# Attention stage of a recommendation tower: two of four attends of a chunk's second heads placed between projection tiles of the next chunk

**Profile.** The page is one execution under the profiler, slowest core; times in us unless marked ns, Lnnn a source line. Parts: engine busy times, 40 slices in busy tenths (PEclk is TensorE's granted clock), DMA queues, the critical chain, the costliest instruction groups (busy, mean ns, idle before and its releaser), DMA issues. The chain is left out here.

```text
span 3073.3 us, 41624 instructions
## 1 busy us (share of the span) xinstructions
PE 2927.1 (95%) x14816; PEld 2376.7 (77%) x14816; DVE 1454.6 (47%) x1617; ACT 1030.0 (34%) x1315; POOL 801.7 (26%) x338
## 2 busy tenths in 40 slices
PE   8999999999999999999799999999889999979998
PEld 7888788787888878788588888888767877835666
DVE  2125644312114545521244444455557777787970
ACT  3122523323112342421323333344335445412433
POOL 4444444344444444444340000000111011000000
PEclk9999999999999999999899999999989999999999
DMA  4333344544322234445533233332443653576310
GB/s 152 97 95 96 93 128 148 179 138 143 101 96 96 89 103 142 138 137 150 192 84 93 79 91 93 109 106 87 159 158 141 236 185 135 211 296 250 148 48 1
DMA packets 236951, 401.16 MB, mean 131 GB/s; under 512 B 16833, under 2 KB 150977, under 8 KB 227138
## 3 DMA queue, kind: packets, MB, share of 16 engines
q1 hardware_dynamic: 234690, 394.17, 39.3%
q10 hardware_dynamic: 1152, 5.77, 0.6%
q0 software_dynamic: 1024, 0.07, 0.1%
HBM read 289.84 MB, written 110.10 MB: 130 GB/s over the span
## 5 line engine op out<-in xcount | busy, mean ns | idle before, releaser
L208 POOL TENSOR_TENSOR w_lo<-raw,w_hi 128x1024 fp32r<-128x1024 f32 x264 | 656.4, 2486 | 824.5 <-ACT w_hi L224 824.5
L418 PE MATMUL acc<-act_hi,w_hi 128*128 128x512 f32 x1600 | 627.4, 392 | 30.0 <-DVE act_lo L380 13.7
L420 PE MATMUL acc<-act_hi,w_lo 128*128 128x512 f32 x1600 | 624.1, 390 | 0.0
L419 PE MATMUL acc<-act_lo,w_hi 128*128 128x512 f32 x1600 | 624.0, 390 | 0.0
L224 ACT ACTIVATE w_hi<-raw 128x1024 fp32r<-128x1024 f32 x264 | 279.5, 1059 | 911.7 <-PE acc L420 899.6
L418 PEld LDWEIGHTS acc<-act_hi,w_hi 128*128 128x128 f32 x1600 | 301.4, 188 | 98.8 <-issue 16.6
L419 PEld LDWEIGHTS acc<-act_lo,w_hi 128*128 128x128 f32 x1600 | 301.5, 188 | 63.2 <-issue 1.0
L420 PEld LDWEIGHTS acc<-act_hi,w_lo 128*128 128x128 f32 x1600 | 301.4, 188 | 62.8
L910 PE MATMUL proj<-s_hi,wt_hi 128*128 128x512 f32 x512 | 205.5, 401 | 19.5 <-DMA s_lo<-s_scratch 15.5
L328 DVE TENSOR_SCALAR stage<-acc,bias 128x512 fp32r<-128x512 f32 x64 | 47.8, 746 | 366.3 <-PE acc L420 365.8
L661 POOL TENSOR_TENSOR pt<-w_t,mask 128x2048 f32<-128x2048 f32 x16 | 60.4, 3773 | 577.2 <-DVE w_t L861 577.1
(11 more groups left out here) (205 smaller groups left out, 4965.3 us busy)
## 6 DMA issues: line engine op xcount, KB each, us to landing
raw<-in_enc_w SPq DMA_DIRECT2D x264, 512.0 KB, 3.5
s_scratch<-stage SPq DMA_DIRECT2D x128, 256.0 KB, 4.4
s_hi<-s_scratch SPq DMA_DIRECT2D x16, 1024.0 KB, 4.8
s_lo<-s_scratch SPq DMA_DIRECT2D x16, 1024.0 KB, 6.8
o_scratch<-o_out SPq DMA_DIRECT2D x128, 128.0 KB, 2.4
o_scratch<-o_low SPq DMA_DIRECT2D x128, 128.0 KB, 2.4
head_o_hi<-o_scratch SPq DMA_DIRECT2D x16, 1024.0 KB, 8.4
head_o_lo<-o_scratch SPq DMA_DIRECT2D x16, 1024.0 KB, 10.4
```

What stands on the lines that cost most here:

```text
L208: pool.tensor_tensor(dst, raw[:, u, :], hi.bitcast(F32), ALU.subtract).then_inc(lo_done, 1)
L418: pe.matmul(acc[u][:, :], wh, hi[:, kk, :], start=kk == 0, stop=False)
L419: pe.matmul(acc[u][:, :], wh, lo[:, kk, :], start=False, stop=False)
L420: last = pe.matmul(acc[u][:, :], wl, hi[:, kk, :], start=False, stop=kk == KT - 1)
```

**Old kernel.**

- median of three: 3076.24 us
- the profiled execution, time: 3075.17 us
- its span in the profile: 3073.3 us
- mean granted clock of TensorE, share of full speed: 0.985
- TensorE busy (matmul): 2927.1 us, 95% of the span
- VectorE busy: 1454.6 us, 47%
- ScalarE busy: 1030.0 us, 34%
- GpSimd busy: 801.7 us, 26%
- start of the first and last attend in the span: 1589.7 us, 2224.8 us

**Reference program.**

```python
def heads(t):                       # Bsz 1024, N 4 tokens, H 8 heads, HD 64
    return t.reshape(Bsz, N, H, HD).transpose(0, 2, 1, 3)
qr = heads(sr @ Wq_r.T + bq_r)      # and qi, kr, ki, vr, vi in the same way
ar = einsum('bhnd,bhmd->bhnm', qr, kr) + einsum('bhnd,bhmd->bhnm', qi, ki)
ai = einsum('bhnd,bhmd->bhnm', qi, kr) - einsum('bhnd,bhmd->bhnm', qr, ki)
mag = sqrt(ar ** 2 + ai ** 2 + 1e-08) * HD ** (-0.5)
w = softmax(mag, axis=-1)
out_r = einsum('bhnm,bhmd->bhnd', w, vr)   # "attend"; out_i the same with vi
```

**Patch.** In the seven bodies of the loop, attends 0 and 1 of the second heads of chunk c stand behind tiles 5 and 6 of `qk(c + 1, 0)`, and the two steps that take their results out stand at the same places on ScalarE and VectorE. Attends 2 and 3 stay behind tile 7. The body of the last chunk keeps its order.

```diff
--- before.py
+++ after.py
@@ -718,7 +718,7 @@
                     row = kind // 2 * HD
                     act.activation(to(ks[row:row + HD, h]), src, ACT.Identity, bias=b).then_inc(even_out, 1)
 
-            def qk(c, hh, n=None):
+            def qk(c, hh, n=None, attended=None):
 
                 if n is not None:
                     act.wait_ge(mag2_set, n + 1)
@@ -728,6 +728,8 @@
                     take_even(c, hh, i)
                     if i == 1 and n is not None:
                         exponent(n)
+                    if attended is not None and i in (5, 6):
+                        take_o(attended, 1, i - 5)
 
             def exponent(n):
                 act.wait_ge(less_top, n + 1)
@@ -745,7 +747,7 @@
                 for g in range(G):
                     take_o(c, 0, g)
                 if not last:
-                    qk(c + 1, 0, 2 * c + 1)
+                    qk(c + 1, 0, 2 * c + 1, attended=c)
                 else:
                     high_wo(0)
                     act.wait_ge(mag2_set, 2 * c + 2)
@@ -753,7 +755,7 @@
                                    bias=tiny[:, 0:1]).then_inc(mag_set, 1)
                     exponent(2 * c + 1)
                     high_wo(1)
-                for g in range(G):
+                for g in range(0 if last else 2, G):
                     take_o(c, 1, g)
 
             for i in range(8):
@@ -870,6 +872,8 @@
                             normalize(n)
                         if i == 3:
                             keep_turned(n)
+                    if attended is not None and i in (5, 6):
+                        take_o_low(attended, 1, i - 5)
 
             def body(c, last):
                 for i in range(8):
@@ -993,6 +997,8 @@
                             turn_magnitudes(n)
                         if i == 3:
                             turn_probabilities(n)
+                    if attended is not None and i in (5, 6):
+                        attend(attended, 1, i - 5)
 
             def body(c, last):
                 for i in range(8):
```

**Predicted.** TensorE was taken to bound the kernel. A wait of 1.43 us less about 0.25 us for returns gave 1.2 us a body, times seven 8.4 us, so 3067.8 us was predicted, between 3064.5 and 3072.0 us.

**Effect.** The edit hardly moved the run time (-0.45%).

The changed kernel takes 3061.42 us (median of five executions, 3060.70 to 3064.55), the kernel before, taken beside it, 3076.24 us (five, 3074.86 to 3079.67). The ratio is 0.9955, with a 95% interval of 0.9943 to 0.9967: faster by 14.8 us (0.45%), where 8.4 us were forecast. The executions of one kernel scatter by 4 to 5 us here, so the medians alone can't say what a part of the change is worth; the traces can.

The account below looks back on a forecast made before the run.

Parts of the forecast that it names:

- the wait for the remainder of attend 0: In each loop body, TensorE waits ahead of attends 2 and 3 for VectorE's remainder; the change removes this, 1.43 us.
- the spread weights are ready in time: Ahead of the moved attend 0, GpSimd ends the weights at 1962.06, before the attend needs them.
- the copies stay off the path: Between attends 0 and 2, copy and remainder of about 1.1 us each fit; if not, about 3082 us.
- no later stage gives the gain back: Behind the attention's loop, no stage has a reason to return any of the 8.4 us.
- The distance from attend 0 to attend 2: In the changed loop body, attend 0 runs about 6.4 us ahead: two tiles of twelve 0.23 us steps, and attend 1.
- the size of the wait: Per loop body, 3.32 us between the starts of the two attend groups less 1.89 us to the next projection: 1.43 us.
- the returns to a projection: On TensorE, two added switches from an attend back to a projection tile cost 0.1 to 0.2 us each, about 0.25 together.

**Why the prediction was wrong: the wait was read too small and the returns too dear.**

**What the change gains.** Before, TensorE ran attend 0 and 1 and then stood idle until ScalarE had copied attend 0 out of its PSUM bank and VectorE had formed the remainder, since attends 2 and 3 write the same two banks. With attend 0 moved ahead of the seventh of the eight projection tiles and attend 1 ahead of the eighth, these tiles run while the banks are emptied. That is the main cause, and the loop shows it: seven bodies took 577.35 us before and 565.35 us after, in two separate traces of the changed kernel, 12.0 us less. It is shown from two sides. A third bank in the old order, with nothing moved, took 6.5 us off the loop and gave 3070.15 us; with the new order the third bank changed the loop by 0.02 us. And with only one of the two attends ahead of the last tile, the idle time merely moved from attend 2 to attend 3 and the kernel took 3075.43 us, ratio 1.000 (0.9991 to 1.001).

**The mechanism that the prediction gave is borne out.** It said that the wait for the remainder of attend 0 is removed, that the spread weights are ready in time (they are, 1.1 us ahead), that the copies stay off the path, and that no later stage gives the gain back. Each of these is in the trace. VectorE waits for TensorE's next tile behind both moved remainders (0.55 and 0.18 us in one body), not TensorE for it. The distance from attend 0 to attend 2 was put at 6.4 us, which leaves out attend 0 itself; from start to start it is 7.25 us (1956.06 to 1963.31), so there is more room than was said.

**The failed step: the size of the wait.** The prediction took 1.43 us per body, as 3.32 us from attend 0 to attend 2 less the 1.89 us from attend 2 to the next projection. But those 1.89 us weren't free of waiting. The trace before showed it, in the 2.14 us of the second group of sixteen matmuls against 1.95 us of the first. In the changed kernel, without a wait, the same group and its return take 1.70 us (1963.31 to 1965.01). So the two pairs need 3.40 us, took 5.21 us (1968.59 to 1973.80), and 1.81 us were lost to waiting: 1.62 us ahead of attend 2 and 0.19 us inside the second group. The single rows split the 0.19 us in about two halves. Attend 2's second matmul starts 0.21 us behind its first (1971.91 to 1972.12), where the others of an attend are 0.11 us apart; the kernel with one attend ahead of the last tile has the same longer step behind its wait (1971.84 to 1972.06). And attend 3's first weights are loaded 0.21 us behind the ones before (1972.68 to 1972.89) where the regular step is 0.11 us, just after VectorE ended the remainder of attend 1 at 1972.83: a second, short wait. The unit that was subtracted held these losses, and so the error counted twice: once in the 0.19 us left out, once in the 0.19 us taken off the wait ahead of attend 2.

**The second failed term: the returns to a projection.** The prediction took off 0.25 us a body for two more of them. The two tiles and four attends take 8.95 us in the changed kernel; two undisturbed tiles of 2.72 us are 5.44 us and two pairs 3.40 us, so that 0.11 us is left for both returns. With attends 0 and 1 put together behind the sixth tile, one return less, the loop gave back only 0.02 us per body. 1.81 less 0.11 is 1.70 us, times seven 11.9 us, against 12.0 us measured in the loop.

**What isn't the change.** The first comparison gave 14.8 us. Of the 13.7 us between the two spans 12.0 are the loop and 1.7 are the head of the next stage (32.9 us before, 31.2 us after). There TensorE waits 2.6 us for ScalarE, and behind this wait the clock was at its lower level before (granted clock 0.85, 11.3 us to the end of the stretch) and stayed at 2.4 GHz after (1.00, 9.7 us). In a second trace of the changed kernel the whole stretch was back at 32.7 us and 0.88, and over more executions (nine against 26) the medians are 12.3 us apart, 3064.13 against 3076.47 us, ratio 0.9963 (0.9953 to 0.9974). With 12.0 in place of 8.4 us the forecast would have been 3064.2 us. The range, 3064.5 to 3072.0 us, was laid around a sum that was too small, and it left out that a median of five moves by some microseconds. In six of the seven traces of all kernels the part behind the wait takes 11.0 to 11.3 us; that it came out at 9.7 us in the trace of the first comparison is luck, and what decides it stays open, as no run controlled it.

**Banks, and when one more pays.** The Trainium skill, in "Perfetto Trace Analysis", section "Optimization Strategy", says that the same gap repeated on the engine that should be saturated can mean too few buffers in SBUF or PSUM. The trace agrees: the gap came in each body, and one more PSUM bank took 0.93 us off a body. The Trainium skill, in "Perfetto Trace Analysis", section "Matmul Optimizations", wants all eight PSUM banks in use. The attention had seven banks in use. In the old order the eighth took 6.5 us off seven bodies, in the new one 0.02 us; in this kernel the bank paid only where a wait for one was left.

**What to carry to other kernels.**

When an engine waits for a buffer that the same group of work filled a moment ago, put independent work between the two uses; one more buffer removes the same wait, and the two gains don't add. Count the work that has to lie between: here the round trip from an attend's start to the free bank was 3.3 us, and with a single attend ahead of the last tile the wait just moved on to the next attend. To size a wait, subtract a unit that is known to be free of waiting, and look inside a merged row for a hidden one; and read a small gain from a fixed pair of instructions in the trace, which repeated to 0.01 us in the two traces of the changed kernel while whole executions scattered by several microseconds.

**What the runs showed of the hardware.**

- Matmuls of 128 x 128 float32 put between projection matmuls cost little extra: 0.11 us for two interruptions. The step behind a single attend is 0.31 us instead of 0.23 us, but the tile starts 0.81 us after the attend began, where each attend of a pair takes 0.85 us; an interruption less was worth 0.02 us.
- Behind a wait of TensorE of 0.5 us and more, the second of these 128 x 128 matmuls starts 0.21 to 0.22 us after the first, where the step is 0.11 us in a stream without a wait.
- A fixed stretch of matmuls behind a wait of TensorE of 2.5 to 2.6 us took 11.0 to 11.3 us in six traces and 9.7 us in one, for the same instructions. The granted clock was 0.85 to 0.87 in the six, with matmuls 0.43 us apart in the first part, and 1.00 in the one, with 0.23 us from one to the next.
- The stretch ahead of it, behind a pause of 13.4 to 15.4 us, began at the lower level in all seven and took 21.6 us in each, although the clock rose 3.1, 4.0 and 4.8 us into it in the three that were read for it: where it rose sooner, TensorE waited longer for ScalarE.
